# Moving one-hots behind the scalings in a three-round graph kernel, and rebuilding how its edge lists are laid out

## The chip, the cores and the metric

The kernel runs on one core of a Trainium2 chip. The metric is the device time of one execution in microseconds (us); of several executions the median counts. PE is TensorE, DVE is VectorE, ACT is ScalarE, POOL is GpSimd and SP is SyncE, which here does nothing but issue transfers. Times inside an execution come from one profiled execution and are counted from the start of its span.

## What is computed

A graph of N = 12,500 nodes with 256 features and E = 212,500 edges sorted by destination; every node has one edge to itself among them. The reference is a graph attention layer with eight heads, a residual and a layernorm, and then two graph convolutions with a linear layer, a residual and a second layernorm:

```python
h = einsum('ni,hio->hno', x, W)                     # 12500 x 256, 8 heads of 32
attn = leaky_relu(attn_src[:, src] + attn_dst[:, dst], 0.2)
e = exp(attn - max(attn))
out = segment_sum(e / segment_sum(e, dst)[dst] * h[src], dst) + x
x1 = layernorm(x + out)
h1 = segment_sum(w * (x1 @ W1)[src], dst) + b1      # _gcn
z  = leaky(concat(h1, x1[root]))
z  = leaky(segment_sum(w * (z @ W2)[src], dst) + b2)
y  = leaky(concat(z, h1[root]) @ Wl + bl)
return layernorm(x1 + y)
```

## The kernel before

**The opening.** SP loads x in 50 batches (`FIRST`: 48 of two tiles of 128 nodes, two of one tile). PE transposes a batch (`turn_x`, L977) and multiplies it by the weights (`mm_x`, L986), ACT copies the product into the row buffers (L753, L754), and SP stores it to `table1` in DRAM (L474). SP issues strictly in order: store of batch b, then load of batch b + 4. Beside this DVE packs the edge lists. Each of the 128 partitions holds a run of 1661 edges (`run_d`, `run_s`, `run_w`), drops the edges of a node to itself by seven rounds of predicated copies (L1271), and POOL scatters what is left to the DRAM lists `flat_d`, `flat_s`, `flat_w`, `flat_fv` (`scatter_runs`, L679), first from 64 partitions, then, when these have landed, from the other 64, since runs overlap. After batch 32 SP waits for all scatters and reads the lists back (`load_rows`, L500 to L507) in 14 transfers, mostly of 512-byte pieces: chunk c of 128 edges goes to partition c mod 128. Then DVE turns the first destination of each group of four chunks into a window start (L1330 to L1338), PE spreads these over the partitions (L1006), DVE subtracts them (L1340), and PE and DVE turn the 13 sets of four tiles from rows into columns (`turn_cols` L996, copies L1348). A few reductions (L1353 to L1385) check that all edges of each group fit in a window of 64 nodes; their result, `windowed_i`, opens the main loops. DVE then clears `sums` and `heads` (L1401, L1402).

**The three rounds.** 1563 chunks of 128 edges make 391 groups of up to four, and 131 blocks of three groups, of which the last has three chunks only. Per chunk POOL issues one indirect gather of 128 rows of the table (L694). Blocks alternate between two slots, and `gather` waits for `group_done` of the same group two blocks earlier before it overwrites it. PE sums a group with four products by a one-hot (L1044) and one for the edges from nodes to themselves (L1049), into a window of 64 nodes; ACT copies that (L790), PE transposes it (L1060) and DVE adds it to `sums`. Rounds two and three weight the one-hots (L1639) and do features beside it.

**Round one** is different, since the weight of an edge comes from a running softmax. `over_blocks_ahead` calls `attend(last, blk, nxt)` on each engine. In words, for one block: DVE adds the score parts (L1443, L1447, L1449), takes the maximum (L1455), PE turns it (L1076), DVE folds it into the running maximum (L1460), PE spreads it (L1083), ACT takes exponentials (L814 to L825), and DVE scales the gathered rows group by group (L1473) and the rows of the nodes themselves once (`scale_selves`, L1486). PE sums the last group of `last` in the middle of this, then groups 0 and 1 of `blk`. Two kinds of one-hot are made ahead for `nxt`: the one that sums rows (`hot`, L1389), whose slot is that of `last`, so that DVE has to wait for all sums of `last`, and the turned one (`hotT`, L1413), by which PE picks the destination scores (`pick`, L1031), from `rel_row`, which SP loads from `rel_flat` (L553). In `attend` on DVE before the change the order is:

```python
if nxt:
    hot_rows(nxt)            # waits group_done; hot L1389, then hotT L1413
if blk:
    dve.wait_ge(prob_ready, blk.b * 3 + 1)
    ...                      # scalings L1473 and L1486
if last:
    add_group(last, len(last.sizes) - 1)
```

SP's list per block in round one (`load_block0`) is three windows of `table_dst` (L549), `rel_row` (L553), `fv_in` (L556), and, when the sums of the block two before are done, three windows of the nodes' own rows (L564).

## Time and profile before

| | us |
|---|---|
| median of 3 runs | 6561.34 (6559.62 to 6565.71) |
| the profiled execution's own time | 6552.14 |
| its span | 6550.3 |
| PE / DVE / ACT / POOL busy | 4910.4 / 2990.7 / 1524.3 / 4516.2 |
| opening, round one's first gather at | 210.56 |
| mean granted TensorE clock | 0.818 of full |

The profile counts POOL as busy while it issues a gather, and leaves some 0.3 us between two gathers as idle time that nothing released ("issue"). Round one's gathers run from 210.56 to 2428, round two's follow a layernorm pass and end near 4480, and round three's fill the rest.

### The profile page before, as it was taken

Reading aid. Unit: us, or ns where it says so; the run is one execution under the profiler, and the core shown is the slowest. Engines: PE = TensorE matmul, PEld = TensorE weight load, DVE = VectorE, ACT = ScalarE, POOL = GpSimd, SP = SyncE. Lnnn points to the kernel's source line nnn. Section 1 sums busy time; section 2 is a strip of 40 time slices with the busy share of each in tenths; the row PEclk is TensorE's granted clock in tenths of the full one; section 3 lists DMA queues with packets and bytes.
Section 4 is the critical chain, followed back from the end, with each engine's and each line's share of the span. In section 5 each row is a group of like instructions: output and inputs, shape, how many; then the busy total and the mean of one; then the engine's idle time right before and its main releaser. Section 6 shows DMA issues by size and latency. Waiting matters only on the chain. (4 is left out here: it accounts for less than half of the span.)

```text
span 6550.3 us, 103912 instructions
## 1 busy us (share of the span) xinstructions
PE 4910.4 (75%) x19579; PEld 2517.9 (38%) x19579; DVE 2990.7 (46%) x8434; ACT 1524.3 (23%) x5108; POOL 4516.2 (69%) x4746
## 2 busy tenths in 40 slices
PE   6677777777777776788888888887777777777776
PEld 5333333333333335444444444443333333333333
DVE  5655555555555557333333333333444444444444
ACT  3222222222222224111111111111222222222222
POOL 1466666666666655777777777776777777777775
PEclk8788787887878885888888888888888888888888
DMA  8444444444444436444444444443444444444443
GB/s 202 125 120 119 120 119 119 119 120 120 119 119 119 120 101 204 125 124 124 125 124 125 125 125 125 125 125 104 127 131 131 131 131 131 131 130 130 131 131 108
DMA packets 502804, 832.58 MB, mean 127 GB/s; under 512 B 172680, under 2 KB 343101, under 8 KB 502749
## 3 DMA queue, kind: packets, MB, share of 16 engines
q0 software_dynamic: 225712, 624.70, 33.7%
q1 hardware_dynamic: 232619, 168.31, 9.0%
q10 hardware_dynamic: 44418, 38.94, 1.9%
q8 instruction: 21, 0.34, 0.0%
q14 instruction: 34, 0.28, 0.0%
HBM read 773.37 MB, written 58.13 MB: 127 GB/s over the span
## 5 line engine op out<-in xcount | busy, mean ns | idle before, releaser
L694 POOL DMA_INDIRECT work<-table,idx x4689 | 4441.6, 947 | 1825.9 <-issue 1277.6
L1044 PE MATMUL wide<-work,hots 128*64 128x256 f32 (+1 forms) x9378 | 3077.9, 486 | 1199.5 <-DMA work<-table,idx 558.4
L1044 PEld LDWEIGHTS wide<-work,hots 128*64 128x64 f32 x9378 | 1488.0, 170 | 2488.4 <-issue 1995.9
L1652 DVE TENSOR_TENSOR sums<-sums,wide 128x128 f32 x782 | 225.5, 288 | 2046.8 <-PE wide L1060 1915.7
L790 ACT ACTIVATE group_sums<-wide 64x256 f32<-64x256 f32 (+1 forms) x1173 | 444.6, 379 | 1926.4 <-PE wide L1049 1915.2
L1049 PE MATMUL wide<-heads 64*64 64x256 f32 (+1 forms) x2346 | 870.5, 456 | 0.0
L1639 DVE TENSOR_SCALAR hots<-wide,rel_cols,heads 128x64 f32<-128x64 f32 x3126 | 811.2, 334 | 93.8 <-DVE sums L1652 89.8
L1060 PE MATMUL wide<-ident,group_sums 64*128 64x64 f32 x2346 | 381.0, 242 | 182.6 <-ACT group_sums L790 158.4
L1049 PEld LDWEIGHTS wide<-heads 64*64 64x64 f32 x2346 | 250.1, 149 | 606.4 <-issue 606.4
L1473 DVE TENSOR_TENSOR work<-work,wide 128x1024 f32<-128x1024 f32 x391 | 465.4, 1218 | 8.6 <-ACT wide L816 0.5
L789 ACT ACTIVATE heads<-wide 64x1 f32 (+1 forms) x391 | 63.6, 163 | 1560.2 <-PE wide L1049 1560.2
L1060 PEld LDWEIGHTS wide<-ident,group_sums 64*128 64x128 f32 x2346 | 231.5, 137 | 486.0 <-issue 486.0
L1389 DVE TENSOR_TENSOR hots<-rel_cols,wide 128x768 f32<-128x768 f32 x131 | 124.4, 950 | 522.4 <-PE wide L1049 522.2
L796 ACT ACTIVATE heads<-ident,heads 64x64 f32<-64x64 f32 x1173 | 318.3, 333 | 162.0 <-issue 117.2
L1175 PE MATMUL wide<-heads 128*96 128x256 f32 (+1 forms) x1040 | 288.6, 401 | 9.9 <-DVE heads L1659 9.9
L764 ACT ACTIVATE idx<-idx_cols 128x12 int32 (+1 forms) x393 | 81.0, 207 | 558.0 <-DMA work<-table,idx 535.4
L1669 DVE TENSOR_TENSOR heads<-wide,heads 96x256 f32<-96x256 f32 x260 | 109.4, 421 | 177.4 <-PE wide L1175 177.4
L1163 PE MATMUL wide<-sums,heads 128*128 (+2 forms) x1040 | 147.9, 286 | 49.6 <-issue 46.7
L1175 PEld LDWEIGHTS wide<-heads 128*96 128x96 f32 (+1 forms) x1040 | 150.2, 164 | 56.3 <-issue 11.1
L1429 DVE TENSOR_TENSOR sums<-sums,wide 128x128 f32 x260 | 75.1, 289 | 208.1 <-PE wide L1063 184.3
L1163 PEld LDWEIGHTS wide<-sums,heads 128*128 128x128 f32 x1040 | 127.1, 192 | 66.6 <-issue 64.5
L1659 DVE SCALAR_TENSOR_TENSOR heads<-heads 128x192 f32<-128x192 f32 x260 | 91.6, 352 | 101.2 <-ACT heads L914 78.9
(193 smaller groups left out, 2724.1 us busy)
## 6 DMA issues: line engine op xcount, KB each, us to landing
heads<-table SPq DMA_DIRECT2D x1173, 64.0 KB
work<-table,idx POOLq DMA_INDIRECT x4689
heads<-rel_flat SPq DMA_DIRECT2D x130, 192.0 KB
table<-work SPq DMA_DIRECT2D x48, 264.0 KB, 2.2
table<-heads ACTq DMA_DIRECT2D x129, 96.0 KB
heads<-table SPq DMA_DIRECT2D x129, 96.0 KB, 2.6
out<-heads ACTq DMA_DIRECT2D x129, 96.0 KB
work<-in_x SPq DMA_DIRECT2D x48, 256.0 KB, 2.9
```

The costliest lines, as they stand in the source:

```text
L694: pool.indirect_dma_start(gathered(blk.slot, widths[r])[0:blk.rows, c, 0:row_widths[r]], None, tables[r], bass.IndirectOffsetOnAxis(ap=idx ...
L790: act.activation(group_sums[half][:, 0:row_widths[r]], banks[2 + half][0:WINDOW, 0:row_widths[r]], ACT.Copy).then_inc(R[r]["group_copied"], 1)
L796: last = act.activation(hot_self[blk.slot][:, q * WINDOW:(q + 1) * WINDOW], ident[HALF:P, HALF:P], ACT.Copy, scale=factor[:, bass.ds(blk.g ...
L1044: mm = pe.matmul(banks[2 + half][0:WINDOW, 0:widths[r]], hot[blk.slot][0:rows, c * WINDOW:(c + 1) * WINDOW], gathered(blk.slot, widths[r]) ...
L1049: mm = pe.matmul(banks[2 + half][0:WINDOW, 0:widths[r]], hot_self[blk.slot][:, q * WINDOW:(q + 1) * WINDOW], self_rows(blk.slot, widths[r] ...
L1060: mm = pe.transpose(banks[6 + half][:, k * WINDOW:(k + 1) * WINDOW], group_sums[half][:, k * P:(k + 1) * P], ident[0:WINDOW, 0:WINDOW])
L1163: mm = pe.matmul(banks[0][:, f * P:f * P + n], W1s[:, k, f * P:(f + 1) * P], sums3[:, k, bass.ds(bt.n0, n)], start=(k == 0), stop=(k == KB ...
L1175: mm = pe.matmul(banks[4 + s][0:n, 0:D], h_t[s][:, k, 0:n], w[:, k, :], start=(k == 0), stop=(k == KB - 1))
L1389: ins = dve.tensor_tensor(to[0:rows, 0:n * WINDOW].rearrange("p (c j) -> p c j", j=WINDOW), rel_cols[0:rows, bass.ds(blk.chunk, n)].unsque ...
L1473: dve.tensor_tensor(v, v, pr.unsqueeze(3).broadcast_to((rows, size, H, HD)), ALU.mult).then_inc(scaled, 1)
L1639: last = dve.tensor_scalar(hot[s][0:rows, c * WINDOW:(c + 1) * WINDOW], iota_p[0:rows, :], rel_cols[0:rows, bass.ds(blk.chunk + c, 1)], w_ ...
L1652: dve.tensor_tensor(win, win, new, ALU.add).then_inc(R[r]["added"], 1)
```

## The change

It has three parts that touch the time, and some that follow from them.

1. **Round one on DVE.** `hot_rows` is split. `turned_hot_rows(nxt)` (with its wait on `rel_in`) stays ahead of the scalings, `hot_rows(nxt)` (with its wait on `group_done`) goes behind them. The clearing of `sums` and `heads` (`clear_stage`) moves from ahead of the first one-hots to behind them, and is now entered after `windowed_i` is read.
2. **The edge lists.** POOL scatters destinations and sources first and weights later, on a semaphore of their own. POOL, not SP, reads the packed lists back, in runs of 13 chunks for each partition (1664 edges, 6656 bytes), two transfers a list. SP's list has no wait for scatters any more. Columns are written with a step of 13 (`"p (c k) -> p k c"`), and two sets are turned and copied at a time over four banks. PE's 13 products that spread the window starts go into `FIRST` behind batch 45 (`BASE_AT`). Weights are turned only after the window check.
3. **The first loads.** SP issues the runs of destinations and sources ahead of all x batches, and waits no longer for the weight matrices before it.

Of the clearing, half of the scattered region is now cleared by ACT, the other half by DVE without a wait for the scatters. A `root2` set of semaphores is merged with `root`, which changes no order.

```diff
-    RELOAD_AT, STORE_REL_AT = 32, FULL_TILES // T0 + 1
+    BASE_AT = 45
-    STORE_PARTS_AT = [34, 47]
+    STORE_PARTS_AT = [40, 49]
...
-            for bt in FIRST[0:2]:
-                load_x(bt)
             sp.wait_ge(rows_zero, RUNS_ZERO)
-            sp.wait_ge(w0_in, 16 * KB)
-            sp.wait_ge(a_in, 32)
             load_runs(run_d, dst, run_in)
             load_runs(run_s, src, run_in)
-            for bt in FIRST[2:X0]:
+            for bt in FIRST[0:X0]:
                 load_x(bt)
             load_runs(run_w, edge_weight, run_in)
...
-                if bt.b == RELOAD_AT:
-                    load_rows()
...
+            pool.wait_ge(packing, PLACED)
+            scatter(0, scattered, *edges)
+            pool.wait_ge(scattered, 16 * 2)
+            scatter(1, scattered, *edges)
+            scatter(0, w_scattered, *weights)
+            pool.wait_ge(scattered, 16 * 4)
+            pool.wait_ge(rows_zero, ROWS_ZERO)
+            load_rows(rows_in, (flat_d, dst_rows), (flat_s, src_rows))
...
+            pool.wait_ge(w_scattered, 16 * 2)
+            scatter(1, w_scattered, *weights)
+            pool.wait_ge(w_scattered, 16 * 4)
+            load_rows(w_rows_in, (flat_w, w_rows), (flat_fv, fv_rows))
...
+                if bt.b == BASE_AT:
+
+                    pe.wait_ge(consts_ok, N_CONSTS)
+                    pe.wait_ge(base_done, 3)
...
-            dve.wait_ge(scattered, 16 * 8)
-            dve.memset(sums[:, 0:RUNS_END], 0.0).then_inc(sums_zero, 1)
-
-            split_part(1)
-
-            dve.wait_ge(rows_in, 16 * N_ROW_DMAS)
+            dve.memset(sums[:, 4 * RW:RUNS_END], 0.0).then_inc(sums_zero, 1)
+
+            dve.wait_ge(rows_in, 16 * 6)
...
+            copy_cols(COLS1 // 2, w_stage, fv_stage)
+
+            def clear_stage():
+                dve.wait_ge(w_saved, 48)
+                dve.wait_ge(parts_out, 16 * (len(PARTS0) + 1))
+                dve.memset(sums[:, RUNS_END:KB * N], 0.0).then_inc(sums_zero, 1)
+                dve.memset(heads[0:HALF, 0:STAGED], 0.0).then_inc(sums_zero, 1)
+                dve.wait_ge(sums_zero, 4)
...
                 if nxt:
-                    hot_rows(nxt)
+                    turned_hot_rows(nxt)
                 if blk:
 
                     dve.wait_ge(prob_ready, blk.b * 3 + 1)
...
+                if nxt:
+                    hot_rows(nxt)
                 if last:
                     add_group(last, len(last.sizes) - 1)
...
+                turned_hot_rows(full_block(0, 0))
                 hot_rows(full_block(0, 0))
+                clear_stage()
                 over_blocks_ahead(dve, attend)
```

The instructions move as follows. First DVE inside the loop of round one, from the second addition of `last` to the third; before the change (`hots<-rel_cols` is the one-hot, `heads<-heads,row_no` the turned one, `work<-work,wide` a scaling):

```order
L1431 TENSOR_SCALAR heads<-zero_win,neg_max 1x64
L1389 ISA [waits r0_group_done]
L1389 TENSOR_TENSOR hots<-rel_cols,wide 128x768
L1411 ISA
L1413 TENSOR_SCALAR heads<-heads,row_no 64x1536 [waits rel_in1]
L1473 TENSOR_TENSOR work<-work,wide 128x4x256 [waits prob_ready]
L1484 ISA
L1485 ISA [waits self_prob]
L1486 TENSOR_TENSOR heads<-heads,wide 64x3x256 [waits self_rows_in0]
L1473 TENSOR_TENSOR work<-work,wide 128x4x256 x2
L1396 ISA
```

The same place in the change:

```order
L1461 TENSOR_SCALAR heads<-zero_win,neg_max 1x64
L1441 ISA
L1443 TENSOR_SCALAR heads<-heads,row_no 64x1536 [waits rel_in1]
L1503 TENSOR_TENSOR work<-work,wide 128x4x256 [waits prob_ready]
L1516 ISA
L1517 ISA [waits self_prob]
L1518 TENSOR_TENSOR heads<-heads,wide 64x3x256 [waits self_rows_in0]
L1503 TENSOR_TENSOR work<-work,wide 128x4x256 x2
L1412 ISA [waits r0_group_done]
L1412 TENSOR_TENSOR hots<-rel_cols,wide 128x768
L1419 ISA
```

The wait for `r0_group_done` and the one-hot behind it now follow the last scaling; nothing is added or dropped.

Then POOL from the first scatter to the first gather of round one; before:

```order
L679 DMA flat_d<-sums,run_off 212608x1 [waits packing,consts_ok]
L679 DMA flat_s<-sums,run_off 212608x1
L679 DMA flat_w<-sums,run_off 212608x1
L679 DMA flat_fv<-sums,run_off 212608x1
L679 DMA flat_d<-sums,run_off 212608x1 [waits scattered,packing]
L455 TENSOR_LOAD windowed_i [waits parts_out,p0_out2,windowed_ok,p0_out1,p0_out0]
```

In the change, from the second half of the destinations on:

```order
L654 DMA flat_d<-sums,run_off 212608x1 [waits scattered]
L654 DMA flat_w<-sums,run_off 212608x1
L661 DMA sums<-flat_d 120x1664 [waits rows_zero,scattered]
L662 DMA sums<-flat_d 1x16x20
L661 DMA sums<-flat_s 120x1664
L675 DMA sums<-flat_d 1x390x1
L654 DMA flat_w<-sums,run_off 212608x1 [waits w_scattered]
L661 DMA sums<-flat_w 120x1664 [waits w_scattered]
L457 TENSOR_LOAD windowed_i [waits parts_out,p0_out2,windowed_ok,p0_out1,p0_out0]
```

POOL has four scatters and ten loads where it had eight scatters in two lots, and its first wait for scatters counts two transfers, not four. (The rows for sources and `flat_fv` stand beside those shown.)

Last, PE at the end of `FIRST` and behind it, in the change (`wide<-ones,sums` spreads the window starts and stood behind the whole of `FIRST` before; `wide<-ident,sums` turns rows to columns):

```order
L1017 MATMUL wide<-ones,sums 128x1 [waits base_done,consts_ok]
L1017 MATMUL wide<-ones,sums 128x1 x12
L993 MATMUL wide<-work 128x272 [waits p0_row,p0_copied]
L984 MATMUL wide<-ident,work 128x84 [waits p0_copied,p0_in1]
L993 MATMUL wide<-work 84x272 [waits p0_row,p0_copied]
L1024 MATMUL wide<-sums,ones 128x391 [waits base_done,p0_row]
L1005 MATMUL wide<-ident,sums 128x128 [waits rows_f]
L1032 MATMUL wide<-ident,worst 1x128 [waits span_step]
L1005 MATMUL wide<-ident,sums 128x128 [waits cols_done,w_rows_in]
L457 TENSOR_LOAD windowed_i [waits windowed_ok,cols_done]
```

Between L1005 and L1032 only destinations and sources are turned; the weights come behind the check.

## Rows read from the trace of the kernel before

**Rows 1.** Windows: busy time of each engine in round two (PE, PEld, DVE, ACT, POOL, clock, DMA)

```profile
2700.00:4480.00 1780.00, 1436.47 (x5696) 757.35 (x5695) 561.90 (x2023) 323.63 (x1070) 1346.38 (x1424) 0.84 0.43 125
```

**Rows 2.** Groups by line, POOL, whole of round one: count, busy, mean ns, idle before, releasers

```profile
L694 POOL DMA_INDIRECT work<-table,idx x1563 | 1481.6, 948 | 830.4 <-issue 438.8 <-PE wide L1049 298.2 <-ACT idx L764 93.4
```

**Rows 3.** Timeline of one block of round one: start, duration, engine, line, idle before

```profile
1205.99 0.95 DVE L1389 TENSOR_TENSOR hots<-rel_cols,wide 128x768 f32<-128x768 f32 x1 [4.09 <-PE wide L1049]
...
1207.63 1.22 DVE L1473 TENSOR_TENSOR work<-work,wide 128x1024 f32<-128x1024 f32 x1
...
1208.98 3.61 PE L1044 MATMUL wide<-work,hots 128*64 128x265 f32 x8 [3.24 <-DVE work L1473]
1212.53 0.66 PE L1049 MATMUL wide<-heads 64*64 64x265 f32 x2
...
1213.92 0.47 SPq L553 DMA_DIRECT2D heads<-rel_flat  x1
1213.94 1.98 PE L1044 MATMUL wide<-work,hots 128*64 128x265 f32 x8 [0.36 <-PE wide L1031]
1214.00 0.94 POOL L694 DMA_INDIRECT work<-table,idx  x1 [2.31 <-PE wide L1049]
...
1214.93 0.26 DVE L1447 TENSOR_TENSOR score<-work,leaky 128x96 f32<-128x96 f32 x1
...
1218.65 3.38 PE L1044 MATMUL wide<-work,hots 128*64 128x265 f32 x8
...
1218.88 0.25 DVE L1431 TENSOR_SCALAR heads<-zero_win,neg_max 1x64 f32 x1
...
1219.05 0.34 ACT L816 ACTIVATE wide<-leaky,neg_max 128x96 f32<-128x96 f32 x1
...
1224.11 0.62 DVE L1413 TENSOR_SCALAR heads<-heads,row_no 64x1536 bf16<-64x1536 bf16 x1
...
1226.12 3.58 PE L1044 MATMUL wide<-work,hots 128*64 128x265 f32 x8 [3.24 <-DVE work L1473]
```

**Rows 4.** Windows: one microsecond at group 0 of that block, the clock third from the end

```profile
1210.00:1211.00 1.00, 1.00 (x4) 0.58 (x3) 1.00 (x1) 0.00 (x0) 0.69 (x2) 0.50 0.55 171
```

**Rows 5.** Timeline: last gather of round one's second block, and the score that waits for it

```profile
239.71 0.95 POOL L694 DMA_INDIRECT work<-table,idx  x1 [0.30 <-issue]
242.73 0.26 DVE L1447 TENSOR_TENSOR score<-work,leaky 128x96 f32<-128x96 f32 x1 [2.60 <-DMA work<-table,idx]
```

**Rows 6.** Timeline of the opening, to the window check

```profile
29.64 0.15 DVE L1252 CAST first_f<-sums 128x1 f32<-128x1 int32 x1 [17.79 <-DMA sums<-in_edge_weight]
...
98.19 1.43 POOL L679 DMA_INDIRECT flat_d<-sums,run_off  x1 [89.06 <-DVE sums L1281]
...
112.68 0.88 POOL L679 DMA_INDIRECT flat_d<-sums,run_off  x1 [8.15 <-DMA flat_fv<-sums,run_off]
...
138.47 1.11 PE L977 MATMUL wide<-ident,work 128*128 128x128 f32 x4 [25.02 <-DMA work<-in_x]
...
179.45 3.89 PE L1006 MATMUL wide<-ones,sums 1*128 1x1 f32 x26
...
199.09 0.63 DVE L1353 TENSOR_SCALAR heads<-wide,row_no 64x391 f32<-64x391 f32 x1
...
208.42 0.14 DVE L1385 CAST windowed_i<-span 1x1 int32<-1x1 f32 x1
```

**Rows 7.** Timeline behind the window check, to the first scores

```profile
210.56 0.98 POOL L694 DMA_INDIRECT work<-table,idx  x1 [93.43 <-ACT idx L764]
210.71 8.75 DVE L1401 MEMSET sums<- 128x10432 f32 x1 [2.15 <-issue]
...
213.69 0.52 SPq L553 DMA_DIRECT2D heads<-rel_flat  x1
...
229.24 0.46 DVE L1443 TENSOR_REDUCE leaky<-wide 128x96 f32<-128x288 f32 x1 [0.65 <-PE wide L1031]
```

**Rows 8.** Transfers: one store of the weight columns, KB and us to landing

```profile
fv_cols<-sums SPq DMA_DIRECT2D x1, 832.0 KB, 5.5
```

More of the change, by code:

```diff
@@ L670, in _, with scatter @@
             pool.memset(heads[:, STAGED:N], 0.0).then_inc(heads_zero, 1)
-            def scatter_runs(half):
+            def scatter(half, done, *pairs):
                 at = slice(half * HALF, (half + 1) * HALF)
-                pool.wait_ge(packing, PLACED)
-                if half:
-                    pool.wait_ge(scattered, 16 * 4)
-                for flat, run in ((flat_d, run_d), (flat_s, run_s), (flat_w, run_w), (flat_fv, run_fv)):
+                for flat, run in pairs:
                     pool.indirect_dma_start(flat, bass.IndirectOffsetOnAxis(ap=run_off[half][:, 0:1], axis=0),
-                                            run[at, 0:RUN], None).then_inc(scattered, 16)
@@ L682, in _, with load_rows @@
-            pool.wait_ge(consts_ok, N_CONSTS)
-            scatter_runs(0)
-            scatter_runs(1)
+                                            run[at, 0:RUN], None).then_inc(done, 16)
+            def load_rows(done, *pairs):
+                whole = FULL_ROWS * CPAD
+                for flat, rows in pairs:
+                    pool.dma_start(rows[0:FULL_ROWS, :], flat[0:whole, :].rearrange("(p e) o -> p (e o)", e=CPAD)).then_inc(done, 16)
+                    pool.dma_start(rows[FULL_ROWS:FULL_ROWS + 1, 0:KEPT - whole],
+                                   flat[whole:KEPT, :].rearrange("(p e) o -> p (e o)", p=1)).then_inc(done, 16)
@@ L836, in attend_windows @@
                 first_idx(0)
+                write_iota()
                 prepare(full_block(0, 0))
@@ L991, in _, with turn_cols @@
             pe.wait_ge(w0_ok, 1)
[L993 to L996 removed]
+            def turn_cols(first, pair, *tiles):
+                for i, k in enumerate(range(2 * pair, min(2 * pair + 2, ROWT))):
+                    for j, rows in enumerate(tiles):
+                        at = (i * 2 + j) * P
+                        mm = pe.transpose(banks[pair % 4][:, at:at + P], rows[:, k * P:(k + 1) * P], ident[:, :])
+                mm.then_inc(cols_turned, 1)
             for bt in FIRST:
@@ L1249, in _ @@
                     red.then_inc(w0_ok, 1)
+            dve.wait_ge(w0_ok, 1)
+            for rows, pad in ((dst_rows, 2 * N), (src_rows, 0), (w_rows, 0.0), (fv_rows, 0.0)):
+                dve.memset(rows[P - 32:P, :], pad).then_inc(rows_zero, 1)
             dve.wait_ge(run_in, 16 * 12)
@@ L1410, in hot_rows, with turned_hot_rows @@
                 one_hot(0, blk, hot[s], R[0]["hot_ready"])
+            def turned_hot_rows(blk):
+                n, s = sum(blk.sizes), blk.slot
                 dve.wait_ge(rel_in[s], 16 * (blk.turn + 1))
```

130 lines of the change are left out of this document (64 added, 66 removed).

## The prediction, made before the changed kernel ran

> **What bounds the kernel now.** I read the windows first. In round two POOL issues 1424 gathers in 1780 us, one every 1.25 us, without a pause [rows 1]: 12 of them, one block, take 15.0 us, and nothing makes that round shorter. Round one issues the same 1563 gathers, but there POOL sat 298.2 us idle until a product of PE (L1049) ended [rows 2]. So round one is bound by something longer than POOL's 15.0 us. The timeline of one block says what [rows 3]. PE begins group 0 of one block at 1208.98 and of the next at 1226.12: 17.14 us a block. Ahead of each it stood 3.24 us until DVE had scaled the rows. DVE could not scale earlier: it stood 4.09 us in front of the one-hot L1389, until PE had ended the last sum of the block before. So two engines wait for each other in turn, and POOL, which needs group 0's slot, waits 2.31 us in place of 0.30. The reader is to see a ring: last sum of `last`, one-hot, turned one-hot, scaling, sum of group 0.
>
> The opening is the second place. To 208.56 the timeline is one chain [rows 6]: loads (DVE starts at 29.64), packing (to 98.19), two lots of scatters, reload, the end of the batches at 179.45, spread window starts, column copies to 199.09, the check. In it PE stood 25.02 us for a load of x, since SP, which issues in order, was waiting for the scatters and then issuing their reload.
>
> **The change, part by part.**
>
> *The one-hot behind the scalings.* The scaling no longer waits for the last sum of `last`. When can it start? The second addition ends at 1218.88 + 0.25 = 1219.13, the turned one-hot takes 0.62 and the exponentials are there at 1219.39 [rows 3], so the first scaling ends by 1219.8 + 1.22 = 1221.0. PE ends the last sum of `last` at 1226.12 - 3.24 = 1222.88. PE then goes straight on. Its ring becomes 17.14 - 3.24 = 13.9 us. It may be shorter: group 0 took 3.61 us at a granted clock of 0.50, the 1.2 GHz level [rows 4], after the wait, and group 1 right behind it 1.98 us [rows 3]; if without the wait group 0 is also at 2.4 GHz, 12.3 us. Both are below POOL's 15.0, so POOL bounds the block and PE waits for gathers instead.
>
> Is the latency short enough for that? Let g be the start of a block's last gather. Its rows are used at g + 3.0 [rows 5]. The last sum of `last` starts 1218.65 - 1214.93 = 3.7 later, takes 4.2, and group 0 with its own rows 2.6 to 4.3: it ends between g + 13.5 and g + 15.2. POOL reacts 0.8 later (the sum ended at 1212.53 + 0.66 = 1213.19, the gather began at 1214.00) and wants to issue at g + 16.25. It does, with 0.2 to 2 us to spare. The one-hot behind the scalings is not needed until a whole block later. The third addition stands behind it, at about g + 13, and the next score at g + 18. Both moves cost nothing, covered by DVE's 4.09 us of idle time; without that cover they would cost the one-hot's 0.95.
>
> So each wait of POOL shrinks from 2.31 to 0.30: 2.0 us for 129 blocks is **259 us**. Checked the other way: 298.2 - 129 x 0.30 = 259.
>
> *The opening.* Without the reload in SP's list the wait of 25.0 goes. The earlier loads let DVE start up to 10 us earlier (it needs three lists, which now share the first 20 us with four batches of x; I take 6), which moves the scatters, not the batches. PE's products for the window starts, 3.9 us, now stand among the batches and add to them. The scatters and the reload now run beside the batches; they had the queues for the 25 us of the wait, so between none and half of that comes back as slower batches. I take a gain of 23 on the 179.45 (bounds 10 and 32): the end of the batches near 156. Behind it, what is left: half the column copies (183.34 to 199.09 held 2.9 us of subtraction and cast, now earlier, and 12.8 of copies, so 6.4), the rows for the nodes themselves (1.5), the check (9.5). The check ends near 173.5 instead of 208.6: **35 us** earlier, and with it the first gather.
>
> Something is given back. Until the check is done DVE used to have nothing else left; now it still has 6.4 us of weight copies, SP stores the columns only then (5.5 us to landing [rows 8]), and only then loads `rel_row` (3.2 us of issues behind the start of its list [rows 7], 3 more to land), for which DVE waits ahead of the clearing. The clearing begins at 210.71; to the scores at 229.24 it is 18.5 us, of which one-hots, PE's picks and gaps are some 2.6, so it takes 15.9. First scores at about 173.5 + 6.4 + 7 + 7 + 1.6 + 15.9, which is 38 us behind the check, where it was 20.8 (229.24 less 208.42) [rows 7]. POOL's first 24 gathers last 30 us from 2 us behind the check; the third block's need group 0 of the first, 10 us behind its scores, so 47 against 32: **15 us** of waiting that were not there.
>
> POOL's plain loads have no row. The nearest are its scatters: 0.88 us when DVE was idle, 1.43 when it was busy [rows 6]. Ten loads and four moved waits at the one or the other make 9 to 14 us, of which the weights' half is hidden. The trace shows that POOL issues slower beside DVE. The Trainium skill ("SBUF — State Buffer", section on the two sides, the trap of DVE blocking DMA) says why this speaks against the change: transfers issued from GpSimd have their descriptors written by its cores, which VectorE locks out during some operations, and SP's are immune. By that rule the reload would wait out DVE's clearing of half of `sums` as well, some 6 us (7284 columns, where 10,432 took 8.75); by the rows it would not, since 24 gathers kept 1.27 us each beside the clearing (23 steps from 210.56 to 239.71). I take the rows and leave 6 us in the range.
>
> *The rest* (merged semaphores, ACT clearing 7284 columns) stands beside waits of ACT, which slept to the check; 0.
>
> **The sum.** 259 + 35 - 15 = 279, and the last blocks end 2 us sooner as PE lags POOL less: 281. Against the profiled execution's 6552.1 that gives 6271. The median of the runs is 9.2 higher, so 6280; I say **6278 us**.
>
> **The rivals.**
>
> *A: PE keeps to 1.2 GHz through groups 0 and 1.* Waiting moves to another place of PE's block, it does not vanish: 15.0 - 12.3 leaves 2.7 us idle ahead of the last sum. The rows show half clock behind each wait and for the 3.4 to 3.6 us of the next group. If group 1 is slow as well, the ring is 13.9 + 1.6 = 15.5, and each block costs 0.5 more: + 70, 6348. Against it: the clock was back for group 1 after one slow group. The Trainium skill ("TensorE: Matmul & The Clock Gate", the section on oscillation) has the same pattern, a wait per tile that makes every tile start cold; the trace agrees for one group in three. Chance 0.08.
>
> *B: the opening gives nothing.* The 15 us behind the check and a slow reload eat the 35. For it: 25 us of queue time have to go somewhere. 259 + 2 alone: 6300. Chance 0.14.
>
> *C: `rel_row` comes late.* SP issues it 8.3 us behind the last sum of a block, at 1213.92, and DVE used it at 1224.11; now it wants it at 1219.1. Landing within 5.2 us costs nothing, and PE feels it only 1.9 us beyond. The trace bounds it: it landed within 10.2 us. At worst PE's ring is (24 + 10.2) / 2 = 17.1 and nothing is won in round one: 6540. Chance 0.03, since stores and loads of such size landed in 5.5 us [rows 8].
>
> *D: slower: PE stays at 1.2 GHz for the whole block.* Place: round one. What PE does at 2.4 GHz now (group 1, its own rows, turns, picks) takes twice as long: three sums of 4.7 and some 4.2 of small products and gaps, 18.3 us against 17.14. It decides when more than two of the three sums and the small products stay slow. 1.2 x 129 = 150 more, less 20 in the opening: 6690. Nothing in the rows shows a block without the full clock. Chance 0.03.
>
> *E: the change does not do it*, for some wait hides the same time. The order of DVE's instructions shows the move in every block. Chance 0.01.
>
> **How the numbers follow.** The forecast has 0.71. Its own range is 6255 to 6305: the opening may give 32 or 10, the waiting behind the check be 5 or 20, POOL lose 6. The range is 6245 to 6348, which takes in B and A. A measurement of this kernel can tell about 0.2%, 13 us, from no change: faster by more, 0.95 (forecast, A, B, half of C); the same 0.02; slower 0.03.
>
> **What would show it.** In the changed profile POOL's idle time for PE falls from 298.2 to about 55; gathers of round one run at 1.25 us with no pause but one near the third block, of 15 us; PE's waits in round one end with DVE's score chain or a gather, not with a scaling; the check ends near 173 and the last gather of round one near 2143. Wrong would be: blocks of over 15.2 us with PE at 0.50 in group 1 (A), the check later than 195 (B), DVE waiting ahead of the turned one-hot (C), or rounds two and three of another length.

## The result, and the profile after

The changed kernel takes 6359.9 us (median of 4 runs, 6349.58 to 6361.68) where the kernel before takes 6560.5 us beside it: a ratio of 0.969, with an interval of 0.9673 to 0.9707. It is faster, as forecast, but 82 us slower than the 6278 us forecast and 12 us outside the range. Its profiled execution took 6349.58 us with a span of 6347.7 us, 202.6 us less than the span before.

First, where POOL's idle time went in the steady part of round one, 400 to 2100 us: the costliest groups of POOL, before and then after (line, engine, operation, count; busy us, mean ns; idle us and what ended it).

```profile
L694 POOL DMA_INDIRECT work<-table,idx x1196 | 1133.6, 948 | 566.1 <-issue 333.6 <-PE wide L1049 232.5
```

```profile
L692 POOL DMA_INDIRECT work<-table,idx x1324 | 1265.6, 956 | 436.8 <-issue 373.6 <-PE wide L1066 63.2
```

There are 128 more gathers in the same 1700 us, and the idle time before PE's product falls from 232.5 to 63.2 us. Not all of the 63.2 is waiting: the waits view counts it as 112 pauses, and 0.30 us of each is the usual gap, so 29.6 us are. A gather also takes 956 ns in the mean, where the rounds that don't have the turned one-hot have 945 (round two) and 949 (round three).

The timeline of one block after the change (start us, us, engine, line, operation, and in brackets the idle time before and what ended it) shows where POOL stands:

```profile
1220.09 0.95 POOL L692 DMA_INDIRECT work<-table,idx  x1 [0.30 <-issue]
...
1223.00 0.26 DVE L1477 TENSOR_TENSOR score<-work,leaky 128x96 f32<-128x96 f32 x1 [3.20 <-DMA work<-table,idx]
...
1223.90 0.27 PE L1093 MATMUL wide<-ident,top 128*1 128x128 f32 x1 [2.23 <-DVE top L1485]
...
1226.04 0.55 PE L1100 MATMUL wide<-run_max,minus_ones 1*128 1x1 f32 x2 [1.55 <-DVE turned_top L1490]
...
1226.52 3.79 PE L1061 MATMUL wide<-work,hots 128*64 128x265 f32 x8
...
1226.95 0.72 DVE L1443 TENSOR_SCALAR heads<-heads,row_no 64x1536 bf16<-64x1536 bf16 x1 [0.18 <-DMA heads<-rel_flat]
...
1230.24 1.12 PE L1066 MATMUL wide<-heads 64*64 64x265 f32 x2
...
1232.18 0.95 POOL L692 DMA_INDIRECT work<-table,idx  x1 [1.15 <-PE wide L1066]
```

The gather at 1220.09 is the last of its block. The one at 1232.18 is the ninth of the next block, so the first of its **third** group, and it waits 1.15 us for the last sum of the block two before. POOL doesn't stop ahead of a first group any more. PE's wait of 3.24 us ahead of group 0 [rows 3] has gone as well: PE was busy from 1215.30 to 1217.20, group 0's time in the block before, at the full clock. The windows show it (columns: stretch, length, busy us of each engine, granted clock, DMA share, GB/s): group 0 after the change, then the last sum after the change, then the last sum before the change.

```profile
1215.30:1217.20 1.90, 1.90 (x9) 0.97 (x9) 1.87 (x3) 0.55 (x2) 1.59 (x2) 1.00 0.46 127
1226.60:1229.60 3.00, 3.00 (x7) 1.59 (x8) 2.76 (x4) 1.77 (x7) 2.39 (x3) 0.50 0.44 117
```

```profile
1219.50:1221.90 2.40, 2.40 (x6) 0.92 (x4) 0.00 (x0) 1.17 (x5) 1.79 (x3) 0.50 0.39 104
```

So the last sum was slow before the change too, 3.38 us [rows 3], and is now slow throughout, 3.79. From 400 to 2100 us two sums of three were slow before, and one of three is after: what got its clock back is group 0.

The opening, in the timeline of the changed kernel:

```profile
26.96 0.15 DVE L1271 CAST first_f<-sums 128x1 f32<-128x1 int32 x1 [2.30 <-DMA sums<-in_edge_weight]
...
104.17 0.88 POOL L654 DMA_INDIRECT flat_d<-sums,run_off  x1 [6.58 <-DMA flat_s<-sums,run_off]
...
109.83 2.48 SPq L471 DMA_DIRECT2D work<-in_x  x1
...
110.70 0.60 POOL L661 DMA_DIRECT2D sums<-flat_d  x1 [2.08 <-DMA flat_s<-sums,run_off]
...
125.64 1.11 PE L984 MATMUL wide<-ident,work 128*128 128x128 f32 x4 [12.45 <-DMA work<-in_x]
...
139.41 1.12 PE L984 MATMUL wide<-ident,work 128*128 128x128 f32 x4 [5.24 <-DMA work<-in_x]
...
146.37 6.82 SPq L476 DMA_DIRECT2D table<-work  x1
...
153.23 0.60 SPq L471 DMA_DIRECT2D work<-in_x  x1
...
159.78 1.11 PE L984 MATMUL wide<-ident,work 128*128 128x128 f32 x4 [9.63 <-DMA work<-in_x]
...
166.40 6.82 PE L1017 MATMUL wide<-ones,sums 1*128 1x1 f32 x26
...
181.63 1.58 PE L1024 MATMUL wide<-sums,ones 1*128 1x391 f32 x4 [0.55 <-ACT heads L752]
...
199.47 0.14 DVE L1408 CAST windowed_i<-span 1x1 int32<-1x1 f32 x1
...
201.69 1.03 POOL L692 DMA_INDIRECT work<-table,idx  x1 [71.48 <-ACT idx L762]
...
220.20 0.62 DVE L1443 TENSOR_SCALAR heads<-heads,row_no 64x1536 bf16<-64x1536 bf16 x1 [14.76 <-DMA heads<-rel_flat]
...
223.93 8.75 DVE L1427 MEMSET sums<- 128x10432 f32 x1 [2.12 <-issue]
...
239.45 0.26 DVE L1477 TENSOR_TENSOR score<-work,leaky 128x96 f32<-128x96 f32 x1
...
249.33 0.94 POOL L692 DMA_INDIRECT work<-table,idx  x1 [17.69 <-PE wide L1066]
...
2226.67 0.99 POOL L692 DMA_INDIRECT work<-table,idx  x1 [0.30 <-issue]
```

The wait of 25.02 us for x [rows 6], behind which there was a second one of 5.98, has become three of 27.3 us in sum. (SPq is SP's queue: when it issued a transfer, and how long the issue took.) The 26 small products stand among the batches and take 6.82 us where they took 3.89 [rows 6]; and the batches end at 181 us, where PE began what follows them at 179.45 before. From there to `windowed_i` it is 18 us instead of 29, and that is the whole gain of the opening: the first gather comes at 201.69 instead of 210.56. POOL issues eight scatters in the changed kernel as in the one before, in three lots where there were two, beside its ten loads. Then DVE waits for `rel_row` until 220.20 ahead of the clearing, the first scores are at 239.45, and POOL stands 17.69 us ahead of the third block. From that gather to the last of round one, 2226.67, it is 1977.3 us for 1538 gathers, or 15.43 us for twelve. The gathers of rounds two and three span 1952.7 and 1957.4 us, within 0.5 us of before.

So the two spans' difference of 202.6 us, for which 281 was forecast, is made of 8.9 at the first gather (forecast: 35), 192.7 between the first and the last gather of round one (forecast: 244, that is 259 less 15), and 1 elsewhere.

### The profile page after: what moved, and what is told of

Read it like the earlier page. It is cut to its first block and busy times, and to the rows that moved or that the text cites. A ratio compares the mean times of both kernels' runs of the same rounds, so it can differ in the third digit from the quotient of the medians.

```text
span 6347.7 us, 103885 instructions
## 1 busy us (share of the span) xinstructions
PE 4780.8 (75%) x19579; PEld 2479.4 (39%) x19579; DVE 2983.7 (47%) x8410; ACT 1530.0 (24%) x5109; POOL 4533.0 (71%) x4756
## 5 line engine op out<-in xcount | busy, mean ns | idle before, releaser
L1061 PE MATMUL wide<-work,hots 128*64 128x256 f32 (+1 forms) x9378 | 2931.7, 467 | 780.5 <-DMA work<-table,idx 558.7
L1061 PEld LDWEIGHTS wide<-work,hots 128*64 128x64 f32 x9378 | 1432.3, 164 | 2007.1 <-issue 1464.5
L1687 DVE TENSOR_TENSOR sums<-sums,wide 128x128 f32 x782 | 225.5, 288 | 2044.8 <-PE wide L1077 1903.1
L1503 DVE TENSOR_TENSOR work<-work,wide 128x1024 f32<-128x1024 f32 x391 | 465.4, 1218 | 9.7 <-ACT wide L821 1.6
L1093 PE MATMUL wide<-ident,top 128*1 128x128 f32 x131 | 35.6, 272 | 288.0 <-DVE top L1485 288.0
L1477 DVE TENSOR_TENSOR score<-work,leaky 128x96 f32<-128x96 f32 x131 | 33.8, 258 | 404.1 <-DMA work<-table,idx 403.8
L1100 PE MATMUL wide<-run_max,minus_ones 1*128 1x1 f32 x262 | 61.6, 302 | 186.6 <-DVE turned_top L1490 186.6
```

Source lines behind the costliest of these rows:

```text
L1061: mm = pe.matmul(banks[2 + half][0:WINDOW, 0:widths[r]], hot[blk.slot][0:rows, c * WINDOW:(c + 1) * WINDOW], gathered(blk.slot, widths[r]) ...
L1503: dve.tensor_tensor(v, v, pr.unsqueeze(3).broadcast_to((rows, size, H, HD)), ALU.mult).then_inc(scaled, 1)
L1687: dve.tensor_tensor(win, win, new, ALU.add).then_inc(R[r]["added"], 1)
```

## The experiments

All ratios are to the kernel before, run on the same chip. Edits are against the changed kernel, where nothing else is said.

**split_only: the kernel before with DVE's split alone.**

```diff
                 if nxt:
-                    hot_rows(nxt)
+                    turned_hot_rows(nxt)
...
+                if nxt:
+                    hot_rows(nxt)
                 if last:
```

> The kernel before with nothing but the move in VectorE's program: the turned one-hot (tensor_scalar into hotT) stays ahead of the scalings, the plain one-hot (tensor_tensor into hot) goes behind them. Theory: all of the gain of round one comes from this move, so round one falls from 17.07 to 15.43 us a block, 6560 - 129 x 1.63 = 6350, and the restart behind the check keeps the old order (no wait of 17.7 us near the third block), so 6347 to 6357. Rival (part of the 1.63 us comes from the opening's new buffers or order): over 6385.

Measured: 6338.1 us, ratio 0.9673 (0.9657 to 0.9689). The expectation was set against 6560 us and the kernel before took 6552.7 here, so by the ratio (0.9673 x 6560 = 6346) this is 1 us under its band: all of the gain comes from these lines, and the rest of the change took some 11 us of it away (0.969 against 0.9673; the intervals overlap, but the next run shows the same loss). The ninth gather of a block waits as in the changed kernel, and a block takes 15.4 us: from 253.0 us on, the first gathers of its blocks come at 253.0, 268.9, 283.9 and 299.8, and over the whole round twelve gathers take 15.44.

**opening_only: the changed kernel with both one-hots ahead of the scalings.**

```diff
                 if nxt:
+                    hot_rows(nxt)
                     turned_hot_rows(nxt)
...
-                if nxt:
-                    hot_rows(nxt)
                 if last:
```

> The changed kernel with both one-hots ahead of the scalings again: the opening and the restart alone. Theory: round one is back at 17.07 us a block; the first gather comes 8.9 us earlier, and the restart gives some of it back unless the slack of the ring (2 us a block) takes it in: 6552 to 6563, that is 0 to 8 us under the kernel before. Rival (the opening's new order also helps round one's blocks): under 6540.

Measured: 6563.4 us, ratio 1.0015 (1.0006 to 1.0025): by itself the new opening makes the kernel some 10 us **slower**. That is little, but none of its ten runs (6558.4 to 6568.1) falls among the thirteen of the kernel before (6548.7 to 6555.3). The first gather is earlier (203.85 us), yet the first scores are 12 us later than the 229.81 us of before, and POOL pays for it at the third block:

```profile
241.74 0.26 DVE L1477 TENSOR_TENSOR score<-work,leaky 128x96 f32<-128x96 f32 x1
```

```profile
251.88 0.94 POOL L692 DMA_INDIRECT work<-table,idx  x1 [17.95 <-PE wide L1066]
```

In the slow old ring nothing takes this in: blocks take 17.07 us as before, and the last gather of round one comes at 2439.58 us, 11.3 later than before. My expectation of 0 to 8 us under the kernel before looked at the first gather and was wrong.

**last_sum_first: is it the third group's slot?** PE sums the last group of `last` at once, ahead of the top's transpose.

```diff
+                if last:
+                    q = len(last.sizes) - 1
+                    pe.wait_ge(scaled, last.group + q + 1)
+                    sum_group(0, last, q)
                 if blk:
                     rows, s = blk.rows, blk.slot
                     pe.wait_ge(top_done, blk.b + 1)
...
                     pe.matmul(max_col, minus_ones[0:1, :], run_max[s][0:1, 0:1], start=True, stop=True).then_inc(max_wide, 1)
-                if last:
-                    q = len(last.sizes) - 1
-                    pe.wait_ge(scaled, last.group + q + 1)
-                    sum_group(0, last, q)
```

> The changed kernel with one block of TensorE's program moved: the third group's sum of the block before stands ahead of the top's transpose instead of behind the maximum, so it no longer waits for the score chain of the next block. Theory (third group's slot binds: POOL waited 38.8 us at the ninth gather of a block): those waits go, a block takes 15.1 to 15.2 us instead of 15.43, 6360 - 129 x 0.3 = 6321, range 6312 to 6328; POOL's idle time for the sum product falls from 63 to under 10 between 400 and 2100 us. Rival 1 (POOL's own slowness beside the turned one-hot explains the rest): no less than 6350. Rival 2 (the top's transpose comes later behind the sum, and the ring through the scores grows): 6360 or more.

Measured: 6398.3 us, ratio 0.977 (0.9754 to 0.9786), 50 us slower than the changed kernel. Rival 2 held. POOL's wait at the ninth gather is gone, but the sum was also what PE did while DVE and ACT worked out the exponentials. In its timeline PE now stands idle there, and in the block shown two sums are slow in place of one:

```profile
1217.30 3.79 PE L1061 MATMUL wide<-work,hots 128*64 128x265 f32 x8 [2.99 <-DVE work L1503]
...
1221.02 1.14 PE L1066 MATMUL wide<-heads 64*64 64x265 f32 x2
...
1223.19 3.54 PE L1061 MATMUL wide<-work,hots 128*64 128x265 f32 x8 [0.50 <-ACT group_sums L795]
```

They are group 0 and group 1; the moved sum runs at the full clock behind them. The mean granted clock over 400 to 2100 us is 0.76 where it is 0.83 after the change, and POOL waits for first groups again. The top's transpose queues behind the moved sum as well; how the 50 us divide between the clock and this delay, no run shows.

**slot_read: release the slot earlier, move nothing.** POOL counts the last matmul that reads gathered rows, not the own-rows product behind it.

```diff
-                        at_least(pool, R[r]["group_done"], (blk.b - 2) * BLOCK_GROUPS + q + 1)
+                        at_least(pool, rows_read if r == 0 else R[r]["group_done"], (blk.b - 2) * BLOCK_GROUPS + q + 1)
...
                                    gathered(blk.slot, widths[r])[0:rows, c, :], start=(c == q * GROUP), stop=False)
+                if r == 0:
+                    mm.then_inc(rows_read, 1)
                 if r == 0 and q == 0:
```

> The changed kernel with one release moved: in round one POOL waits for the last matmul that reads the gathered rows of a group (a count of its own) instead of for the group's own-rows product behind it, which takes 0.66 to 1.12 us more. Nothing else in any engine's order moves. Theory (the third group's slot comes free up to 0.87 us too late in about 70 of 126 blocks, 38.8 us): the excess at the ninth gather goes, a block takes 15.43 - 0.31 = 15.1 to 15.2 us, and the kernel 30 to 39 us less than the changed one: ratio to the kernel before 0.963 to 0.965 instead of 0.969. Rival (blocks are held by the scores and the clock, not by the slot): 0.968 or more.

Measured: 6305.4 us, ratio 0.9626 (0.9613 to 0.9639), so by the ratios some 42 us less than the changed kernel, and the theory holds. The waits view of 400 to 2100 us (us in total, times, longest) has nothing left over the 0.30 us gap, and the last gather of round one comes at 2188.80 us after a third block that began at 251.04: 15.12 us for twelve gathers.

```profile
POOL work L692 <- issue: 379.9, 1247, 0.3
POOL work L692 <- PE wide L1061: 31.7, 104, 0.3
```

**turned_twice: the longer gathers.** The turned one-hot is written twice in a row.

```diff
+                dve.tensor_scalar(hotT[s][:, 0:n * P], rel_row[s][:, 0:n * P], row_no[HALF:P, 0:1], None, ALU.is_equal).then_inc(hotT_first, 1)
+                dve.wait_ge(hotT_first, blk.b + 1)
+                dve.sem_inc(waited, 1)
                 dve.tensor_scalar(hotT[s][:, 0:n * P], rel_row[s][:, 0:n * P], row_no[HALF:P, 0:1], None, ALU.is_equal).then_inc(hotT_ready, 1)
```

> The changed kernel with the turned one-hot (tensor_scalar of 64 x 1536 bf16, 0.62 us) written twice in a row in each block; the result is the same. Theory of a collision (a gather whose descriptors POOL writes beside this instruction takes 1.04 to 1.21 us instead of 0.95): the time lost to longer gathers doubles from 15 to some 30 us over round one, and the scalings start 0.7 us later, which the third group's slot feels too: 15.43 + 0.12 + up to 0.7, so 6375 to 6450. Rival (the longer gathers have another cause, such as the DMA queues): the number of gathers over 1.0 us and their total stay as they are, and only the scalings' delay shows.

Measured: 6357.4 us, ratio 0.9702 (0.9686 to 0.9719), within the interval of the changed kernel; the mean gather goes from 956 to 959 ns, not to 967. By the time neither theory is confirmed, but the traces decide between them. In the changed kernel, from 400 to 2100 us, 63 gathers took over 1.0 us (up to 1.34), every one of them beside the turned one-hot; the 1161 gathers that met none took 945 ns in the mean. Of the 63, 60 had started inside the instruction, and each ended 0.81 to 0.82 us behind its end. So it is this instruction, and not the DMA queues. Here is one of them, and then one of turned_twice:

```profile
533.38 0.62 DVE L1443 TENSOR_SCALAR heads<-heads,row_no 64x1536 bf16<-64x1536 bf16 x1 [0.99 <-DMA heads<-rel_flat]
533.52 1.29 POOL L692 DMA_INDIRECT work<-table,idx  x1 [0.30 <-issue]
```

```profile
995.90 0.62 DVE L1444 TENSOR_SCALAR heads<-heads,row_no 64x1536 bf16<-64x1536 bf16 x1 [0.91 <-DMA heads<-rel_flat]
996.02 1.40 POOL L693 DMA_INDIRECT work<-table,idx  x1 [0.30 <-issue]
996.68 0.62 DVE L1447 TENSOR_SCALAR heads<-heads,row_no 64x1536 bf16<-64x1536 bf16 x1 [0.16 <-DVE heads L1444]
```

The gather at 996.02 ends at 997.42, which is 0.90 us behind the first write and only 0.12 behind the second: it went on when the first had ended, and the second hardly held it again. That is why writing it twice did not double the loss. The run also says that scalings that begin some 0.8 us later cost nothing: they aren't on the ring that binds.

**turned_plain_form: the same question with another form.** On top of slot_read:

```diff
-                dve.tensor_scalar(hotT[s][:, 0:n * P], rel_row[s][:, 0:n * P], row_no[HALF:P, 0:1], None, ALU.is_equal).then_inc(hotT_ready, 1)
+                dve.tensor_tensor(hotT[s][:, 0:n * P], rel_row[s][:, 0:n * P], row_no[HALF:P, 0:1].broadcast_to((HALF, n * P)), ALU.is_equal).then_inc(hotT_ready, 1)
```

> The kernel of the run slot_read with the turned one-hot in another form: tensor_tensor against the row number broadcast over 1536 columns in place of tensor_scalar (0.62 us, bf16 in and out). The result is the same; the instruction will take 1.0 to 1.7 us. Theory (the fast form of this instruction keeps POOL from writing a gather's descriptors, 14 us of longer gathers over round one): gathers beside it take 0.95 us again, a block takes 15.0 us instead of 15.10, and unless the longer instruction costs as much, the kernel is 8 to 13 us faster: 0.961 instead of 0.9626. Rival (any VectorE instruction on this memory, or the transfers, cause it): as many gathers over 1.0 us as before, 0.9626 or more.

Measured: 6424.2 us, ratio 0.9806 (0.9793 to 0.9819), 119 us slower than slot_read. My guess at the form was wrong, and the result bears the mechanism out all the same, with a longer instruction. Timeline, and POOL's group from 400 to 2100 us:

```profile
1262.00 1.75 DVE L1445 TENSOR_TENSOR heads<-heads,row_no 64x1536 bf16<-64x1536 bf16 x1
...
1262.74 1.84 POOL L692 DMA_INDIRECT work<-table,idx  x1 [0.30 <-issue]
...
1264.88 0.95 POOL L692 DMA_INDIRECT work<-table,idx  x1 [0.30 <-issue]
```

```profile
L692 POOL DMA_INDIRECT work<-table,idx x1273 | 1313.5, 1032 | 387.7 <-issue 364.3 <-PE wide L1061 23.5
```

A gather that starts inside this instruction ends 0.82 us behind its end, here 1264.58 against 1263.75, and so do 106 of the 108 that start inside one from 400 to 2100 us; the 74 that had begun before it took their usual 0.94 to 0.95. POOL waits for nothing else: 23.5 us in 77 pauses is the usual 0.30 us each. The mean gather went from 954 to 1032 ns, which over 1273 gathers is 99 of the 1700 us, and over the 1563 of the round 122, the whole difference. Scalings and clearings beside gathers lengthen none: in the changed kernel L1503 and L1518 at 534.03 and 535.28 ran beside the gather at 535.12, which took 0.95 us, and each of these reads one input of a pair from PSUM (`wide`); L1427 cleared from 223.93 beside gathers of 0.94 to 0.95.

**clear_first: the restart.** DVE clears ahead of the first one-hots.

```diff
+                clear_stage()
                 turned_hot_rows(full_block(0, 0))
                 hot_rows(full_block(0, 0))
-                clear_stage()
```

> The changed kernel with VectorE's clearing of the sums (8.75 + 5.0 us) ahead of the first block's one-hots instead of behind them. The stores it waits for have landed near 212.8 us, while the one-hots wait for rel_row until 220.2. Theory: the clearing starts some 8 us earlier, the first scores come near 230 instead of 238.9, the wait of POOL at the third block falls from 17.7 to 8 to 10 us, and the kernel is 7 to 10 us faster than the changed one: ratio 0.9675 to 0.968. Rival (the later blocks' slack takes it in either way): 0.969.

Measured: 6340.7 us, ratio 0.9684 (0.967 to 0.9697); the intervals of this and the changed kernel overlap, so the time alone does not decide. The trace does: the clearing begins at 208.38 us instead of 223.93, and POOL's wait at the third block is 10.00 us, where the nine kernels with the change's restart have 16.6 to 20.4.

```profile
235.63 0.94 POOL L692 DMA_INDIRECT work<-table,idx  x1 [10.00 <-PE wide L1066]
```

**parts_late, base_in_wait and weights_late: three edits of the opening.** The first moves the store of `table_dst`'s first part behind batch 48, the second puts the 26 products ahead of batch 45's turning, the third holds the weights' scatters and reload back until batch 46.

```diff
-    STORE_PARTS_AT = [40, 49]
+    STORE_PARTS_AT = [48, 49]
```

```diff
-    BASE_AT = 45
+    BASE_AT = 43
...
                 mm_x(bt)
-                if bt.b + 2 < len(FIRST):
-                    turn_x(FIRST[bt.b + 2])
                 if bt.b == BASE_AT:
...
                     mm.then_inc(base_mm, 1)
+                if bt.b + 2 < len(FIRST):
+                    turn_x(FIRST[bt.b + 2])
```

```diff
-            scatter(0, w_scattered, *weights)
             pool.wait_ge(scattered, 16 * 4)
...
+            pool.wait_ge(p0_row, 46)
+            scatter(0, w_scattered, *weights)
             pool.wait_ge(w_scattered, 16 * 2)
```

> The changed kernel with the first store of table_dst (560 KB in small pieces) behind batch 48 instead of behind batch 40, so that it doesn't stand between the loads of x. TensorE waited 9.6 us for a load of x just behind it (from 150 to 159.8 us), the DMA share was 1.14 there. Theory (the queues were full, this store among them): that wait falls to under 3 us, the batches end and the window check comes 6 to 9 us earlier: first gather at 193 to 196 instead of 201.7. Rival (the wait has another cause): first gather within 2 us of 201.7.

> The changed kernel with TensorE's 26 products of the window starts moved from behind batch 45 to between the products of batch 43 and the turning of batch 45, where it waited 9.6 us for a load of x. They took 6.8 us among the batches. Theory: the 6.8 us go into the wait, and the first gather comes at 194 to 196 instead of 201.7. Rival (the batches behind are held by the loads of x all the same): within 2 us of 201.7.

> The changed kernel with POOL's scatters and reload of the two weight lists held back until batch 46 of x is through, instead of beside batches 41 and 42; no batch needs them. Theory (the gain forecast for the opening was lost to full DMA queues: scatters and reload beside the loads of x): TensorE's waits for loads of x between 105 and 145 us fall from 17.7 to under 12 us in sum and the window check comes 5 to 8 us earlier; the weight columns come later, so the kernel's time changes little: 0.968 to 0.970. Rival (the waits come from the edges' reload alone): the waits stay at 17 us.

Measured: ratios 0.9672, 0.9682 and 0.9679, each below the changed kernel's 0.969 but with an interval that overlaps its own, and first gathers at 190.19, 190.44 and 191.88 us. One profile is a weak measure here: seven kernels whose opening up to that gather is the changed one's have it between 195.82 and 204.29 us, 199.9 in the mean (three with the old opening: 207.20 to 210.56, 208.9 in the mean, so that the gain of the new opening is 9 us by this measure too). All three lie below the lowest of the seven, by 8 to 10 us in the mean.

For two of them the trace shows the mechanism. The wait of 9.63 us at 159.78 is not one for a slow load. SP's issue of a store at 146.37, the next one behind the first store of `table_dst`, took 6.82 us, where 0.38 is usual, and only then did SP issue the load for which PE stood. In the kernel before the issue at the same place took 8.76 us, and PE's second wait, of 5.98, followed it. In parts_late this long issue stands behind the last load of x and PE's third wait is gone; in base_in_wait the issue takes 8.26 us, but PE makes the 26 products meanwhile and then waits 0.27 us.

In weights_late the proof is missing. PE's waits for x between 105 and 145 us come to 12.4 us, but other kernels with the unchanged opening have 12 to 18; PE's busy time in the stretch, 27.3 us, is the highest, but not by much (22.3 after the change, 26.0 in clear_first). The first wait of the changed kernel was one for a slow load: that issued from 109.83 to 112.31 was needed at 125.64, 13.3 us later, where half of such loads land within 3.0 us, and POOL's two large reloads beside it took 8.3 and 10.9. That the queues were too full is argued from this and from the windows, and tried by no run that decides it:

```profile
105.00:145.00 40.00, 22.31 (x93) 17.75 (x92) 13.39 (x16) 9.13 (x22) 9.96 (x16) 0.79 0.86 236
145.00:160.00 15.00, 5.37 (x28) 4.20 (x27) 1.92 (x6) 3.07 (x8) 0.00 (x0) 0.75 1.43 145
```

**Two versions that beat both kernels.** split_and_release is the kernel before with the edits of split_only and slot_read, and with the `root2` semaphores merged with `root`, as in the change; all_moves is the changed kernel with slot_read, clear_first, parts_late and base_in_wait.

> The kernel before with the two edits of round one alone: VectorE's plain one-hot behind the scalings (0.967 by itself) and POOL's release by the last matmul that reads the gathered rows (0.0065 by itself on the changed kernel). Theory: they add, with blocks of 15.1 us and the opening and the restart of the kernel before: ratio 0.960 to 0.962, some 6300. Rival (the third group's slot of this opening was freed by other slack): 0.964 or more.

> The changed kernel with four edits of the earlier runs together: release by the last matmul that reads the rows, clearing ahead of the first one-hots, the first store of table_dst behind batch 48, the products of the window starts ahead of batch 45's turning. Theory: they add, for they stand in different places: the changed kernel's 0.969 less 0.0065, less 0.001 to 0.002 for the clearing, less 10 to 16 us for the two in the opening: 0.957 to 0.960, first gather at 182 to 188 us. Rival (both opening edits take the same wait of TensorE for a load of x): first gather at 190, ratio 0.960 to 0.961.

Measured: 6298.9 us, ratio 0.9615 (0.9602 to 0.9628), and 6289.4 us, ratio 0.9602 (0.9589 to 0.9615). The first confirms that the two edits of round one add. In the second the two opening edits do not add, as the rival said: the first gather comes at 191.37 us, as with either alone, since both take the same 9.6 us of PE's waiting. The intervals of the two ratios overlap, but the two ran on one chip, and their runs do not: 6297.2 to 6305.4 and 6287.3 to 6292.7. So the edits of round one in the old kernel give 252 of the 262 us, and the whole of the opening's rebuilding, with its edits, the other 9 or 10.

## Why the prediction was right or wrong

**What bounded the kernel: right.** The ring through the one-hot was the bound of round one, and breaking it gave a ratio of 0.967 by itself. Group 0 without the wait ran at the full clock; its slot is not late in any block after the restart.

**"It does, with 0.2 to 2 us to spare": the step that failed.** I worked out when the ring frees the first group's slot and asked for nothing else. The third group's slot is freed by the last sum of `last`, which PE runs in the middle of the next block's score chain. My own terms would have said so: it ends at g + 3.0 + 3.7 + 4.2 = g + 10.9, POOL reacts 0.8 later, and it wants that slot eight gathers after the block's first, at g + 1.25 + 10.0 = g + 11.25. That is 0.45 us late. In the block shown the sum and its product took 4.91 us at 1.2 GHz, and POOL waited 0.85 us over its gap. Blocks took 15.43 us instead of 15.0, which is 55 us over the 128 blocks behind the restart: slot_read brought 0.31 us of the 0.43 back, and the longer gathers (11 ns x 12 = 0.13) are the rest. The forecast's 259 was 6 us too small the other way, since the 1562 steps of 1.25 us take 1952.5 of the 2217.7 us that they took before, which leaves 265. So 55, and 2.4 more at the restart, less 6, are the 51 us by which 244 missed 192.7.

**"POOL's 15.0": 0.12 us too little.** The trace before had the sign of it, 948 ns against 945, in a place that cost nothing. I weighed POOL's lock-out only for the reload and the clearing, and not for the one-hot in every block. Beside the clearing there was none: the six loads of destinations and sources were issued in 0.50 to 0.65 us each. The rule that I read as a price of 6 us does not give one, for the Trainium skill ("SBUF — State Buffer", section on who interferes with whom) excepts, on this chip, a DVE instruction with at most one SBUF input outside the two-port modes, and the clearing has no input.

**The opening: 35 forecast, 8.9 measured.** The failing term is "a gain of 23 on the 179.45". From the end of the batches to the check I had 17.5 us, and it took 18. But the batches ended at 181, not 156: PE's wait did not vanish with SP's list, since its causes stayed. From 105 to 140 us the DMA share was 0.90 before the change, so the wait stood over busy queues, and the reload went through the same ones again; that these made the new first wait is argued, not shown. The issue behind the store of `table_dst` was not in my sum at all, and is shown by parts_late. I let at most half of the 25 us come back; nearly all of it did: 27.3 us of waits against 31.0. The products, taken at 3.9 us, cost 6.8.

**The restart: 15 forecast, 17.4 measured.** By the row that I went by (L1473, at 238.89) the first scores came 39.4 us behind the check, for 38. My 47 should have been 48, and the 15 a 16. Right in kind and size; but I set it against a gain of 35, and against 9 it is a loss, as opening_only showed.

**The rivals.** Rival A (group 1 slow too) did not happen, though its 6348 us is near the result: PE is slow in the last sum, and groups 0 and 1 are not. That the numbers meet is luck. The rival also misread its rows: the pattern that it takes from the Trainium skill ("TensorE: Matmul & The Clock Gate", the section on oscillation), a wait ahead of work that then starts cold, stood in the trace before for two groups in three, group 0 and the last sum, and stands in the one after for one. Rival B's condition held in full (check at 199.5, later than 195), and by opening_only the opening even cost 10 us; yet its 6300 was set without the third slot. C's sign is there, DVE does wait for `rel_row` (75.6 us in 106 waits), and costs nothing, as turned_twice shows for twice that delay. D and E did not happen.

## What to carry to other kernels

Where a ring is broken, work out the release time of every buffer the freed engine will ask for, the last as well as the first: a slot whose release sits behind the next block's longest wait is the next bound. Release a buffer by the last instruction that reads it, not by the end of the step it belongs to; that took one semaphore and gave 0.65%. Before the next experiment on an instruction that seems to slow another, line up the two instructions' ends in the trace at hand: that told more than running it twice. An instruction standing in the middle of a wait may be what fills it: moving it out cost 50 us. And when a wait for a load disappears from one list, ask what the queues were carrying during it, and which issue of that list was slow.

## What the runs showed of the hardware

- **POOL's gathers stop beside two kinds of DVE instructions.** A gather that starts inside a `tensor_scalar` of 64 x 1536 bf16 (0.62 us), or inside a `tensor_tensor` of the same size with both inputs in SBUF (1.75 us), ends 0.82 us behind that instruction's end, and takes up to 1.34 and 2.5 us for 0.945; one that had begun before it mostly isn't held (3 of 70 and none of 74 from 400 to 2100 us). The Trainium skill ("SBUF — State Buffer", section on who interferes with whom) says that an instruction of DVE in a two-port mode holds the pair of ports that it shares with GpSimd for the whole of it, and that one with two SBUF inputs contends with a GpSimd instruction that reads SBUF. The trace agrees for both forms. The same section tells of a probe in which a `tensor_tensor` did not stall a transfer; for the indirect gathers here it does, and the measurement decides. I had expected the second form to be free.
- **POOL's plain loads are issued in 0.50 to 0.65 us**, less than an undisturbed indirect one (0.88 to 0.95), also beside DVE's clearing from 110.37 to 116.5 us.
- **SP's issue behind the first store of `table_dst` is long.** It took 3.8 to 9.0 us in all fourteen profiles, where such a store is mostly issued in 0.38. What holds it no run shows.
- **Weight loads of PE with a step are slower.** The 26 products that read 128 numbers 13 apart as weights took 6.82 us, with 352 ns (median) for a weight load; with the numbers side by side they took 3.89 [rows 6], with 187, at about the same granted clock, 0.74 and 0.76.
